# Linear-attention weights: scaling and low halves moved from ScalarE and VectorE to GpSimd

### Which function is being tuned?

```python
def reference(x, ctx_768, ...):
    x = x + _L0_xattn_ref(_layernorm(x), ctx_768, ...)   # 8 x 64 queries, 8 x 1601 keys, 16 heads of 32
    x = x + _L0_attn_ref(_layernorm(x), ...)             # linear attention: Wq, Wk, Wv, Wo of 512 x 512
    x = x + _L0_ffn_ref(_layernorm(x), ...)              # 8 experts, top 2, computed densely
    return x

def _L0_attn_ref(x, Wq, bq, Wk, bk, Wv, bv, Wo, bo):
    Q = (x @ Wq.T + bq).reshape(b, s, H, D)
    K = (x @ Wk.T + bk).reshape(b, s, H, D)
    V = (x @ Wv.T + bv).reshape(b, s, H, D)
    Q = elu(Q) + 1.0
    K = elu(K) + 1.0
    KV = jnp.einsum('bshd,bshe->bhde', K, V)
    Z = 1.0 / (jnp.einsum('bshd,bhd->bsh', Q, K.sum(axis=1)) + 1e-06)
    out = jnp.einsum('bshd,bhde,bsh->bshe', Q, KV, Z).reshape(b, s, E)
    return out @ Wo.T + bo
```

### What was edited?

The parts of the four weights are no longer scaled by ScalarE and again by VectorE while they are split. GpSimd scales the part in place, one weight step ahead (`scale_part`, at the end of its step); ScalarE waits for it and copies the high half; GpSimd subtracts the low half, behind `pair_low` of the same step. The first weight is loaded in step 2 of batch 6, where it was step 3. The two bias rows are loaded after batch 0 and the output bias is added to x in batch 1, where it was batch 6; the key bias row is loaded ahead of batch 3.

```diff
--- before.py
+++ after.py
@@ -232,7 +232,7 @@
         st_in = [sem(f"st_in{i}") for i in range(2)]
         row_in, key_row_in, last_row_in, be_in = (sem(n) for n in ("row_in", "key_row_in", "last_row_in", "be_in"))
         wg_in = sem("wg_in")
-        scaled_ok = sem("scaled_ok")
+        scaled_ok, part_scaled = sem("scaled_ok"), sem("part_scaled")
         hi2_ok, lo2_ok = sem("hi2_ok"), sem("lo2_ok")
         wg_ok = sem("wg_ok")
         ot_full, ot_hi_ok, ot_ok = sem("ot_full"), sem("ot_hi_ok"), sem("ot_ok")
@@ -251,6 +251,7 @@
         SPLIT = 4
         ORDER = [(B - 2, g) for g in (4, 5, 6, 7)] + [(B - 1, g) for g in (0, 1, 2, 4)]
         WSTEPS = {at_step: divmod(i, 2) for i, at_step in enumerate(ORDER)}
+        SCALED = {at_step: divmod(i, 2) for i, at_step in enumerate([(B - 2, 3)] + ORDER[:-1])}
 
 
 
@@ -371,7 +372,7 @@
                 sp.dma_start(wg_raw, wg).then_inc(wg_in, 16)
 
 
-        LOADS = {(B - 2, 3): (0, 1), (B - 2, 6): (2,), (B - 1, 0): (3,), (B - 1, 2): (4,), (B - 1, 5): (5,)}
+        LOADS = {(B - 2, 2): (0,), (B - 2, 3): (1,), (B - 2, 6): (2,), (B - 1, 0): (3,), (B - 1, 2): (4,), (B - 1, 5): (5,)}
 
         def tail_sync(sp):
             stage_weight(sp, NW + 1)
@@ -387,17 +388,21 @@
         def slot_of(i):
             return w_slots[i] if i < NW else e_slots[(i - NW) % 2]
 
+        def scale_part(pool, w, hf):
+            pool.wait_ge(st_in[w % 2], 16 * (w // 2 + 1))
+            k = slice(2 * hf, 2 * hf + 2)
+            nc.gpsimd.tensor_scalar(stages[w % 2][:, k, :], stages[w % 2][:, k, :], WS, None, ALU.mult).then_inc(part_scaled, 1)
+
         def weight_hi_part(act, w, hf):
-
-            act.wait_ge(st_in[w % 2], 16 * (w // 2 + 1))
+            act.wait_ge(part_scaled, 2 * w + hf + 1)
             k = slice(2 * hf, 2 * hf + 2)
-            nc.scalar.mul(slot_of(w)[0][:, k, :], stages[w % 2][:, k, :], WS).then_inc(hi2_ok, 1)
-
-        def weight_lo_part(dve, w, hf):
-            dve.wait_ge(hi2_ok, 2 * w + hf + 1)
+            nc.scalar.copy(slot_of(w)[0][:, k, :], stages[w % 2][:, k, :]).then_inc(hi2_ok, 1)
+
+        def weight_lo_part(pool, w, hf):
+            pool.wait_ge(hi2_ok, 2 * w + hf + 1)
             k = slice(2 * hf, 2 * hf + 2)
             hi, lo = slot_of(w)
-            d = nc.vector.scalar_tensor_tensor(lo[:, k, :], stages[w % 2][:, k, :], WS, hi[:, k, :], ALU.mult, ALU.subtract)
+            d = nc.gpsimd.tensor_tensor(lo[:, k, :], stages[w % 2][:, k, :], hi[:, k, :], ALU.subtract)
             if hf:
                 d.then_inc(lo2_ok, 1)
 
@@ -980,11 +985,13 @@
                     elif g % 2 and g < 4:
                         stack_keys(sp, i, g, after_final(fillers(g)[2]))
 
-            for i in range(B - 2):
+            batch(0)
+            load_rows(sp)
+            for i in range(1, B - 2):
+                if i == 3:
+                    load_key_row(sp)
                 batch(i)
-            load_rows(sp)
             batch(B - 2, B - 2)
-            load_key_row(sp)
             batch(B - 1, B - 1)
             load_last_row(sp)
             tail_sync(sp)
@@ -1027,7 +1034,11 @@
                         split_lo(pool, g, 1 - par, i * KC + (KC + g + 1))
                     if not (final and g == NP - 1):
                         pair_low(pool, i * NP + (g + 2))
-                    if wb == B - 2 and 3 <= g < 3 + TT:
+                    if (wb, g) in WSTEPS:
+                        weight_lo_part(pool, *WSTEPS[wb, g])
+                    if (wb, g) in SCALED:
+                        scale_part(pool, *SCALED[wb, g])
+                    if i == 1 and 3 <= g < 3 + TT:
                         add_bias(pool, rowb[:, 0, :], g - 3)
                     if final and g == 3:
                         norm_rstd(pool, TT)
@@ -1446,8 +1457,6 @@
                         n += 1
                         if m == 0 and final and g >= 6:
                             feature(dve, g - 6, phi_k[:, g - 6, :])
-                        if m == 0 and (wb, g) in WSTEPS:
-                            weight_lo_part(dve, *WSTEPS[wb, g])
                     if final and g == 3:
                         dve.wait_ge(wg_in, 16)
                         nc.vector.tensor_scalar(wg_hl[:, 0], wg_raw, WS, None, ALU.mult).then_inc(wg_ok, 1)
```

### What did one profiled run look like?

One profiled execution on the slowest core, in us unless ns is written; L12 is line 12 of the kernel. 1 busy time (PEld: TensorE's weight loads), 2 busy tenths in 40 slices (PEclk: granted clock), 3 DMA queues, 4 the chain that ended last, 5 costly groups with the idle time before them and its releaser, 6 DMA issues.

```text
span 781.2 us, 18099 instructions
## 1 busy us (share of the span) xinstructions
PE 733.0 (94%) x7532; PEld 546.6 (70%) x7532; DVE 566.6 (73%) x897; ACT 479.3 (61%) x727; POOL 322.5 (41%) x117
## 2 busy tenths in 40 slices
PE   4989999999999999999999999898878679999998
PEld 2677788788888888888888878677754446644443
DVE  6456777777787787877877787778887875875542
ACT  4456778877877787787688778667765333120110
POOL 2315635733753673474466357454332532200000
PEclk9999999999999999999999999999997978999999
DMA  8432473363346236334623644633541021102211
GB/s 319 141 91 55 94 217 70 70 185 90 84 97 203 65 72 200 91 77 99 190 65 76 208 96 103 180 69 108 136 122 62 1 71 51 56 1 73 93 49 54
DMA packets 40702, 81.72 MB, mean 105 GB/s; under 512 B 21544, under 2 KB 21672, under 8 KB 38832
## 3 DMA queue, kind: packets, MB, share of 16 engines
q1 hardware_dynamic: 40624, 80.61, 37.6%
HBM read 38.33 MB, written 1.05 MB: 50 GB/s over the span
## 4 chain that ended last, share of the span: by engine, by line
PE 80%; DVE 8%; ACT 4%; SPq 3%; issue 3%; DMA 2%; POOL 1%; ACTq 0%; DVEq 0%; POOLq 0%
PE banks L323 61%; PE banks L1070 5%; PE banks L1090 5%; DVE probs L1349 2%; PE banks L1078 2%; PE banks L1083 2%; PE banks L1105 2%; SPq L357 1%; SPq L346 1%; PE banks L531 1%; ACT pp L1225 1%; DMA kv_mem<-kst 1%; DVE kv_mem L309 1%; ACT kv_mem L1188 1%; DVE tile_mx L1337 1%
## 5 line engine op out<-in xcount | busy, mean ns | idle before, releaser
L1005 POOL TENSOR_TENSOR pp<-probs,pp 124x1664 f16<-124x1664 f32 x64 | 214.1, 3345 | 296.6 <-ACT pp L1225 296.6
L323 PE MATMUL banks<-wkv_hi,ctx_hi 128*124 128x256 f16 (+1 forms) x624 | 172.6, 277 | 0.5 <-DVE kv_mem L1330 0.5
L323 PE MATMUL banks<-wkv_hi,ctx_lo 128*124 128x256 f16 (+1 forms) x624 | 170.9, 274 | 0.0
L323 PE MATMUL banks<-wkv_lo,ctx_hi 128*124 128x256 f16 (+1 forms) x624 | 170.8, 274 | 0.0
L1337 DVE TENSOR_REDUCE tile_mx<-banks 124x128 f32<-124x1664 f32 x64 | 121.0, 1891 | 57.8 <-PE banks L1070 57.8
L1349 DVE TENSOR_TENSOR probs<-banks,mx_row 124x1664 f32<-124x1664 f32 x64 | 121.0, 1890 | 21.3 <-ACT mx_row L1216 19.5
L323 PE MATMUL banks<-ctx_hi,wkv_hi 128*128 128x403 f16 x384 | 129.2, 336 | 0.0
L323 PE MATMUL banks<-ctx_hi,wkv_lo 128*128 128x403 f16 x384 | 129.0, 336 | 0.0
L323 PE MATMUL banks<-ctx_lo,wkv_hi 128*128 128x403 f16 x384 | 128.9, 336 | 0.0
L1229 ACT ACTIVATE probs<-probs 124x1664 f32<-124x1664 f32 x64 | 101.8, 1591 | 25.3 <-DVE probs L1349 21.1
L1225 ACT CAST pp<-probs 124x1664 f16<-124x1664 f32 x64 | 100.9, 1577 | 0.1
(11 more groups left out here) (157 smaller groups left out, 1082.5 us busy)
## 6 DMA issues: line engine op xcount, KB each, us to landing
ctx_raw<-in_ctxt SPq DMA_DIRECT2D x24, 806.0 KB, 6.4
kv_mem<-kst SPq DMA_DIRECT2D x192, 100.8 KB, 2.2
kv_mem<-zt_hi SPq DMA_DIRECT2D x128, 100.8 KB, 2.2
ctx_raw<-in_we SPq DMA_DIRECT2D x8, 1024.0 KB, 4.8
kv_mem<-zt_lo SPq DMA_DIRECT2D x64, 100.8 KB, 2.2
q<-q_all SPq DMA_DIRECT2D x96, 16.0 KB, 1.9
xs<-in_x SPq DMA_DIRECT2D x4, 256.0 KB, 5.2
kv_mem<-in_wq SPq DMA_DIRECT2D x1, 1024.0 KB, 7.2
```

The source lines that it names most:

```text
L323: mm = nc.tensor.matmul(dst, (lh, ll)[a], (rh, rl)[b], start=first and i == 0, stop=last and i == n - 1)
L1005: nc.gpsimd.tensor_tensor(p_lo, pair_of(n), p_hi, ALU.subtract).then_inc(p_lo_ok, 1)
```

### What were the times without the change?

| | |
|---|---|
| median of 3 runs | 785.12 us (780.81 to 785.5) |
| profiled execution, its own time | 783.34 us |
| its span | 781.2 us |
| granted TensorE clock, mean | 0.976 of full speed |
| TensorE busy | 733.0 us (94%) |
| VectorE busy | 566.6 us (73%) |
| ScalarE busy | 479.3 us (61%) |
| GpSimd busy | 322.5 us (41%) |

### What happened to the run time?

Run time went up by 4.8%.

| | before | after |
|---|---|---|
| median | 785.3 us (780.81 to 785.5, 4 runs) | 821.67 us (817.34 to 822.97, 4 runs) |
| profiled span | 781.2 us | 821.1 us |
| granted TensorE clock, mean | 0.976 | 0.948 |
| TensorE busy | 733.0 us | 750.3 us |
| VectorE busy | 566.6 us | 552.3 us |

The changed kernel is slower: ratio 1.0476, 95% interval 1.0449 to 1.0504. VectorE gave up 14 us of work and GpSimd took on 36 us; the span grew by 39.9 us.

The account below looks back on a forecast made before the run. In eight weight steps a loop through ScalarE and VectorE, not TensorE, bounds the kernel. ScalarE's 7.7 us delay less VectorE's 2.3 us gives 5.4 us in six steps, 32 us: 785 + 32 = 817 us, range 803 to 830.

Parts of the forecast that it names:

- The loop: In eight weight steps of the last two batches, ScalarE and VectorE, not TensorE, set the period, 9.90 and 10.12 us.
- the weight's low half: On GpSimd, behind the low half of the probabilities: 2.1 us of ScalarE's added wait, sized by elements.
- a delay of 7.7 us to ScalarE: ScalarE's high half starts later by 0.2 + 3.3 + 2.1 + 2.1 us, waiting for GpSimd's scaling.
- VectorE's 2.3 us: VectorE's making of the weight's low half, 2.29 us, is removed from the loop.
- The low half of the probabilities: On GpSimd, starts only when ScalarE's cast has ended, ahead of the weight's low half and the scaling: 3.34 us.
- The mis-sized term: GpSimd's scaling in place of 1,024 columns: 1.3 to 3 us, say 2.1, estimated from a 512-column addition of 1.76 us.
- The six full steps: Steps whose scaling follows a low half in the step before: net growth 5.4 us each, 32 us together.
- The two edge steps: First weight step gains a scaling wait but loses its load wait, about +1 us; the eighth saves about 1.
- the bias additions: On GpSimd, they leave idle time and go where it has idle time: worth nothing.
- the transfers: The first weight step loses its wait for the load, netted against the scaling wait to about +1 us.
- TensorE's clock: A fall of the clock in TensorE's longer idle times could add some; no size given, outside the sum.
- The forecast of the other side: If scaling were done before ScalarE arrives, seven steps lose 2.29 us until TensorE bounds: about 777 us; faster by over 1%: 0.05.

### Why was the prediction right?

**The cause.** The changed kernel is slower because ScalarE, at the head of its step, waits for a scaling that GpSimd issues behind two other instructions (the low halves of the probabilities and of the weight) which can only start when ScalarE's own cast of the step before has ended. Moved in front of them, with the same instructions on the same engines, the scaling left a kernel of 770.3 us; behind them it is 821.7 us. This order is worth 51 us. It costs more than the whole slowdown of 36 us, since the rest of the change is a gain: in the set of runs that gave the 770.3 us, the kernel before took 783.6 us, 13 us more. About 4 us of this come from the earlier load (779.4 us with the bias rows and the load moved alone) and 8.9 us from the low half taken off VectorE (779.2 us with the scaling issued first and the low half left on VectorE).

**The loop, and that ScalarE's program is in order.** The prediction said that the weight steps are held by a loop through ScalarE and VectorE with a period of 9.9 to 10.1 us and not by TensorE, and that the wait would enter it in full. It did: the period became 16.15 us, and ScalarE stood still for 8.37 us in front of the weight's high half, with the cast for the next value job stuck behind it. With the scaling put ahead of the weight's low half, so that only this left the wait, the period fell to 14.09 us, that is by about that instruction's own length, and the kernel took 807.6 us.

**The terms of the growth.** The prediction added up a delay of 7.7 us to ScalarE, less VectorE's 2.3 us, or 5.4 us a step. Measured: 8.37 us of delay and 6.25 us a step. The low half of the probabilities was right at 3.34 us, the weight's low half at 2.12 us against 2.1. The mis-sized term is the scaling, taken as 2.1 us out of a range of 1.3 to 3 and measured at 2.77 us. It was sized from a mean of 1.76 us for a bias addition of 512 columns, and that mean mixes additions of 1.26 and 1.27 us with two of 2.24 and 2.25 us that were stretched beside VectorE's work. The six full steps together grew by 35.8 us (4.55 + 6.25 + 6.25 + 6.25 + 6.25 + 6.27), where 32 were predicted. The Trainium skill, in "GPSIMD Engine Reference", section "Engine selection", puts a one-input operation on GpSimd at roughly line rate and a two-input one at about half the speed of VectorE; here the one-input scaling (float32, 128 x 1024) took 2.77 us and the two-input subtraction of the same shape 2.12 us, so the first half of this was not borne out, and the measurement decides.

**The two edge steps and the loads.** The prediction gave the first step about +1 us, took about 1 us off the eighth (both left out of its sum), and took the bias additions to be worth nothing. The eighth period fell by 1.08 us. The first period grew by 2.36 us: ScalarE waited 6.30 us for the scaling where it had waited 2.79 us for the load, and VectorE's low half, 1.21 us there, fell out. The step of the prediction that failed is the transfers: moving the bias rows and the first load without touching the weights' arithmetic made the kernel 4 us faster (779.4 us). ScalarE's 2.79 us wait for the first weight disappeared, and TensorE's wait for the next stacked keys fell from 3.69 to 0.99 us. The prediction had seen the first of these and netted it against the new wait, and had not seen the second, although the trace of before showed a wait for the keys in that step. So the true balance is about 779 + 42 and not 785 + 32; against the kernel with rows and load moved alone each of six steps grew by 6.2 to 6.3 us and the first by 4.2 us. That the load and not the bias rows gave the 4 us is read from these waits; no run moved one without the other. Two misses in opposite directions, 10 us too little growth and 6 us too high a start, left a median 4.7 us from the predicted 817 us: that it came so close is in part luck.

**TensorE's clock.** The prediction kept it out of the sum and said it could add some. In the loop it added nothing. The stretches of the changed kernel (length, busy us and instructions of PE, PEld, DVE, ACT, POOL, granted clock, DMA share, GB/s):

```profile
545.00:560.00 15.00, 9.63 (x93) 7.98 (x92) 5.80 (x10) 5.82 (x9) 8.19 (x3) 0.84 0.00 0
575.00:590.00 15.00, 10.49 (x83) 8.87 (x84) 5.40 (x10) 6.54 (x11) 8.20 (x3) 0.73 0.01 2
```

TensorE has about a third of the time free, the granted mean is 0.84 in one stretch and 0.73 in the other, that is a mix of 2.4 and 1.2 GHz, and the periods there are 16.15 and 16.15 us: the loop doesn't run through TensorE. Behind the loop a lower clock did cost a little: the last 336 matmuls of the experts' chain took 75.67 us at a granted mean of 0.96 in the changed kernel and 74.48 us at 0.98 before. It isn't shown that the idle time in the loop brought this about, since with the period at 14.09 us the same matmuls took 74.48 us.

**The forecast of the other side.** The strongest way to a faster kernel was said to be a scaling that is ready before ScalarE comes to it, with about 777 us. With the scaling issued first the kernel took 770.3 us. Then TensorE bounds the typical step at 8.2 us, where the loop had taken 9.9 to 10.1 us, and TensorE is busy for all of 15 us in 15. That bound was right in kind, and so was its size: 8 us were predicted, and taking VectorE's low half away was worth 8.9 us. The rest of the gain is mostly the 4 us of the earlier load. One of the weight steps still took 13.04 us, as TensorE waited 2.53 us for the stacked keys and then had a low clock (granted 0.54).

### What carries over to other kernels?

- When work moves to an idle engine, ask where in that engine's program it stands and what the instructions in front of it wait for. GpSimd had 117 us of idle time in front of one instruction; the same scaling put into that idle time or behind the instruction that waits there made 770 or 822 us.
- A consumer that waits at the head of an in-order step for a producer that starts only after the consumer's last step closes a loop. Add up the loop once around; the engines' busy shares (GpSimd 44%, ScalarE 58%) don't show it.
- A load issued one step sooner may pay twice, for its own wait and for the transfers issued after it. Here both waits became shorter (2.79 us to none, 3.69 to 0.99 us), in a run that moved the bias rows too.

### What did the runs show of the hardware?

VectorE's subtraction of a weight's low half (two SBUF operands, 128 x 1024) took 1.21 or 1.22 us in three of the eight parts of the kernel before, and 2.29 us in the other five. GpSimd's timeline and VectorE's, two neighbouring steps:

```profile
510.22 3.34 POOL L1005 TENSOR_TENSOR pp<-probs,pp 124x1664 f16<-124x1664 f32 x1 [7.37 <-ACT pp L1225]
513.52 1.27 POOL L430 TENSOR_TENSOR xs<-xs,rowb 128x512 f32<-128x512 f32 x1
521.83 3.35 POOL L1005 TENSOR_TENSOR pp<-probs,pp 124x1664 f16<-124x1664 f32 x1 [7.04 <-ACT pp L1225]
525.13 2.25 POOL L430 TENSOR_TENSOR xs<-xs,rowb 128x512 f32<-128x512 f32 x1
```

```profile
515.14 1.21 DVE L400 SCALAR_TENSOR_TENSOR w_mem<-ctx_raw,w_mem 128x1024 f16<-128x1024 f32 x1
523.96 2.29 DVE L400 SCALAR_TENSOR_TENSOR e_mem<-ctx_raw,e_mem 128x1024 f16<-128x1024 f32 x1
```

At 515.14 GpSimd had nothing to do and VectorE took 1.21 us. At 523.96 GpSimd was in the middle of its 3.35 us, which end at 525.18, and VectorE ended at 526.25, 1.07 us later; GpSimd's bias addition, issued at 525.13, ended at 527.38, 1.13 us behind VectorE, and is shown with 2.25 us instead of 1.27. So the two ran one after the other, each for about its own length. In the kernel with only the bias rows and the first load moved, two of these subtractions took 1.86 and 1.75 us, and each ended 1.08 us behind GpSimd's low half of the probabilities: the later VectorE's began, the less was added. The Trainium skill says the same in "SBUF — State Buffer", section "SBUF: two separate sides": the port pair that the two engines share is locked for a whole instruction, by a VectorE operation with two SBUF inputs among others, and the other engine blocks. The trace agrees: about 1.1 of the 2.29 us that the change took out of the loop were a wait for GpSimd. VectorE's subtraction of the maxima, which reads PSUM, took 1.88 to 1.89 us beside GpSimd's work both before and after, and the scaling on GpSimd rose from 2.77 us on average to 3.52 us in the kernel in which it is issued first and VectorE makes the low halves again (seven of the eight took 3.62 or 3.63 us).
